# The opening of a two-layer kernel, ordered by token halves

## What was changed

VectorE measures tiles 0 and 1 and normalises them, then measures tiles 2 and 3, splits the first half's turned tokens and normalises the second half. ScalarE rounds the first weight piece and the first half's tokens before it takes the second half's deviations, and copies the first half plain before it rounds the second half's tokens. TensorE turns tiles 0 and 1, does the first values product, turns tile 2, runs the first router call, and turns tile 3. GpSimd's weight remainders wait for two normalised tiles instead of four. The warm-up has 12 matmuls instead of 15; 7 more follow tile 1 (2 before), and 2 follow tile 3 as before.

```diff
-WARM_UP, WARM_TURN = 15, (0, 2, 0, 2)
+WARM_UP, WARM_TURN = 12, (0, 7, 0, 2)
...
             keep_warm(WARM_UP, out_ps)
-            turn_tokens(0, range(TT))
+            turn_tokens(0, (0, 1))
             values(0, [0])
+            turn_tokens(0, (2,))
             router(0, rw0, LOG0, (0, 1))
+            turn_tokens(0, (3,))
             values(0, [1])
             router(0, rw0, LOG0, (2, 3))
             project(0, 0)
...
             deviations(0, 0)
+            split_hi(0)
+            tokens_high(0, 0)
             deviations(0, 1)
-            split_hi(0)
             split_hi(1)
-            tokens_high(0, 0)
+            tokens_plain(0, 0)
             tokens_high(0, 1)
-            tokens_plain(0, 0)
             tokens_plain(0, 1)
             split_hi(2)
             v_high(0, [0])
...
-                for t in range(TT):
-                    dve.wait_ge(tok_loaded[t], 16)
-                    measure(0, t)
                 for n in range(HALVES):
+                    for t in (2 * n, 2 * n + 1):
+                        dve.wait_ge(tok_loaded[t], 16)
+                        measure(0, t)
+                    if n:
+                        tokens_low(0, 0)
                     normalise(0, n)
-                for n in range(HALVES):
-                    tokens_low(0, n)
+                tokens_low(0, 1)
...
-            pool.wait_ge(tok_normed, TT)
+            pool.wait_ge(tok_normed, TT // 2)
             for p in range(6):
                 split_lo(p)
```

## The program it belongs to

```python
xn = layernorm(x)                       # over 256 channels
v = xn @ Wv; q = xn @ Wq; k = xn @ Wk   # 8 kv heads, 16 query heads, 128 wide
log_g = log_sigmoid(6.906768 + xn @ Wg) # decay, cumulated over tokens
a = causal((q k / sqrt(128)) ** 2 * exp(G_t - G_s)); y = (a @ v) / sum(a)
s = y @ Wc + bc
x = x + s * silu(experts(xn, router = sigmoid(xn @ Wr + br)))
# then a second layer of the same frame: gated mixer, 16 experts
```

## Baseline

| | before |
|---|---|
| median of 3 runs, us | 372.7 (371.55 to 395.89) |
| the profiled execution's own time, us | 370.83 |
| its span, slowest core, us | 369.1 (cores 366.4 to 369.1) |
| granted TensorE clock, cores | 0.996 to 0.999 |
| busy: PE, DVE, ACT, POOL | 96%, 68%, 64%, 56% |
| chain that ended last | PE 70%, DVE 9%, DMA 7%, ACT 7%, POOL 4% |

### Its profile

The page is one execution under the profiler, slowest core; times in us unless marked ns, Lnnn a source line. Parts: engine busy times, 40 slices in busy tenths (PEclk is TensorE's granted clock), DMA queues, the critical chain, the costliest instruction groups (busy, mean ns, idle before and its releaser), DMA issues.

```text
span 369.1 us, 5888 instructions; the slowest of 8 cores (366.4 to 369.1 us)
## 1 busy us (share of the span) xinstructions
PE 355.5 (96%) x2055; PEld 313.7 (85%) x2055; DVE 251.7 (68%) x464; ACT 236.6 (64%) x440; POOL 205.2 (56%) x187
## 2 busy tenths in 40 slices
PE   7999999999999999999999999999999999999993
PEld 6768888899999999999999889988998768888882
DVE  3494489978697977777675667576557859835443
ACT  2556898888888786747666567564858444645431
POOL 1633757847465666607777788771324555647521
PEclk9999999999999999999999999999999999999998
DMA  6324320311212101183877687964202276565101
GB/s 163 84 106 115 70 75 28 101 71 30 59 30 57 59 0 31 18 216 118 226 203 193 184 194 189 215 165 129 87 1 87 56 260 154 162 141 164 79 0 57
DMA packets 17676, 40.41 MB, mean 109 GB/s; under 512 B 2576, under 2 KB 3568, under 8 KB 17648
## 3 DMA queue, kind: packets, MB, share of 16 engines
q1 hardware_dynamic: 17648, 40.05, 40.6%
HBM read 39.40 MB, written 0.64 MB: 108 GB/s over the span
## 4 chain that ended last, share of the span: by engine, by line
PE 70%; DVE 9%; DMA 7%; ACT 7%; POOL 4%; issue 2%; SPq 1%; DVEq 0%; POOLq 0%; ACTq 0%
PE ring_ps L114 12%; PE ring_ps L115 11%; PE ring_ps L116 11%; PE acc_ps L114 5%; PE acc_ps L116 5%; PE acc_ps L115 5%; DMA w_raw<-in_w_e 3%; PE acc_ps L595 3%; PE one_ps L602 3%; PE acc_ps L578 3%; PE one_ps L586 3%; PE one_ps L114 2%; PE acc_ps L577 2%; PE one_ps L116 2%; PE one_ps L115 2%
## 5 line engine op out<-in xcount | busy, mean ns | idle before, releaser
L1586 POOL TENSOR_TENSOR w_lo<-w_raw,w_hi 128x512 fp32r<-128x512 f32 (+1 forms) x44 | 69.9, 1593 | 40.1 <-ACT w_hi L872 31.3
L114 PE MATMUL ring_ps<-xn_hi,w_hi 128*128 128x512 f32 (+1 forms) x184 | 72.2, 393 | 1.4 <-DVE scratch L1405 0.9
L1607 POOL TENSOR_TENSOR a_lo<-scratch,a_hi 128x512 fp32r<-128x512 f32 (+2 forms) x48 | 55.6, 1178 | 29.2 <-ACT scratch L931 29.2
L115 PE MATMUL ring_ps<-xn_lo,w_hi 128*128 128x512 f32 (+1 forms) x184 | 70.3, 382 | 0.0
L116 PE MATMUL ring_ps<-xn_hi,w_lo 128*128 128x512 f32 (+1 forms) x184 | 70.1, 381 | 0.0
L1618 POOL TENSOR_TENSOR scratch<-scratch 128x512 f32<-128x512 f32 x32 | 44.1, 1379 | 26.2 <-ACT scratch L962 26.1
L872 ACT ACTIVATE w_hi<-w_raw 128x512 fp32r<-128x512 f32 (+1 forms) x58 | 42.1, 729 | 3.7 <-DMA w_raw<-in_w_e 3.3
L114 PEld LDWEIGHTS ring_ps<-xn_hi,w_hi 128*128 128x128 f32 x184 | 34.7, 189 | 7.7 <-DVE scratch L1405 1.3
L116 PEld LDWEIGHTS ring_ps<-xn_hi,w_lo 128*128 128x128 f32 x184 | 34.6, 188 | 7.0
L1341 DVE TENSOR_TENSOR ring_ps<-ring_ps,scratch 128x512 f32<-128x512 f32 (+2 forms) x48 | 28.4, 604 | 17.6 <-PE ring_ps L116 15.0
L115 PEld LDWEIGHTS ring_ps<-xn_lo,w_hi 128*128 128x128 f32 x184 | 34.8, 189 | 4.9 <-issue 0.2
(11 more groups left out here) (274 smaller groups left out, 976.0 us busy)
## 6 DMA issues: line engine op xcount, KB each, us to landing
w_raw<-in_w_e SPq DMA_DIRECT2D x34, 256.0 KB, 4.6
scratch<-gates SPq DMA_DIRECT2D x16, 512.0 KB, 6.2
w_raw<-in_w_e SPq DMA_DIRECT2D x20, 384.0 KB, 3.8
v_hi<-gates SPq DMA_DIRECT2D x8, 512.0 KB, 6.5
w_raw<-in_w_qk SPq DMA_DIRECT2D x8, 384.0 KB, 5.2
wc_raw<-in_w_c SPq DMA_DIRECT2D x8, 256.0 KB, 2.7
scratch<-g_rows SPq DMA_DIRECT2D x7, 256.0 KB, 4.5
w_raw<-in_w_v SPq DMA_DIRECT2D x4, 256.0 KB, 4.2
```

Of the source, the lines that this page charges most:

```text
L114: pe.matmul(out, w_hi, x_hi, start=first, stop=False)
L115: pe.matmul(out, w_hi, x_lo, start=False, stop=False)
L1586: pool.tensor_tensor(w_tile(w_lo, p), w_raw[:, p % RAW_SLOTS, 0:width], w_tile(w_hi, p).bitcast(F32), ALU.subtract).then_inc(w_lo_pool, 1)
L1607: pool.tensor_tensor(a_lo[:, at:at + width], att[:, at:at + width], a_hi[:, at:at + width].bitcast(F32), ALU.subtract).then_inc(a_ready, 1)
```

## Forecast, written ahead of the run

TensorE was taken to bound the kernel (96% busy). A 0.6 us later project(0, 0) less 0.5 us of pauses came to about nothing on 371 to 372.7 us: forecast 372.0 us, range 370.0 to 374.2 us.

## Timing with the edit

Change in run time: +0.58%.

In the comparison the changed kernel takes 1.0058 times as long as before, 95% interval 1.0035 to 1.0082: about 2.2 us on the 372.3 us of before. The median over all its executions, 390.33 us, is no measure of the change, since 13 of its 22 executions, and one of the 22 of before, ran with one die or more at a lower clock. The profiled execution took 373.29 us.

What follows compares the result with a forecast made beforehand.

Steps and rivals of the forecast that it cites:

- The chain through the late qk piece: ScalarE to GpSimd: first qk weights rounded at about 15.2 us, 2 us later; remainder ends near 17.9 instead of 15.9.
- The base it was set against: Start of project(0, 0) on TensorE: 17.25 us before the change, about 0.6 us later after it.
- the gain that I gave the first values product: On TensorE, with GpSimd's remainders done near 10.8 us: the product ends near 12 us, 2.5 us earlier.
- The routing: Ahead of project(0, 0): done 1.2 us earlier, though project(0, 0) still waits for GpSimd's remainder.
- The pause behind the second router call: On TensorE before project(0, 0): it waits for GpSimd's remainder of the qk weights and starts about 0.6 us later.
- The earlier gate chain: Behind project(0, 0): can remove some of TensorE's 0.7 us of pauses, entered in the sum as 0.5 us won.
- The late load of the second head's weights: Slot freed 2 us later, load after 22 us, ScalarE waits, TensorE loses 2 to 3 us more: 375 us.

## Looking back

### Why the prediction was wrong

**The main cause.** The change put tile 3's turn behind the first values product and the first router call, and the rounding of the first qk weights stands on ScalarE behind the copies of that tile. The weights were rounded at 15.28 instead of 11.52 us on core 7, and the first projection started at 18.08 instead of 15.87 us in the mean of the cores. With that one rounding moved ahead of the second half's copies, the projection started at 16.35 us and the small matmuls behind the first head's projections, the decay sums, came at 24.56 instead of 26.57 us (23.44 before the change). The mean span of the cores was then 1.2 us above before, where the change as it is lay 3.0 us above on another chip; the ratios of the times were 1.0046 and 1.010. With tile 3 also turned ahead of the router call, two warm-up matmuls less and GpSimd's third remainder held back until all four tiles are normalised, the ratio was 1.0005.

**The chain through the late qk piece: right.** I had the first projection wait for GpSimd's remainder (the low part) of the first qk weights until about 17.9 us. It started at 18.05 us on the slowest core, with the rounding at 15.28 us where I had 15.2.

**The base it was set against: wrong, and this is the step that failed.** I set the delay of the projection at 0.6 us, against a start of 17.25 us before, from the slowest core's trace. On that core the last token tile was measured from 7.66 us; on the seven others from 5.8 to 6.4 us, and their projection started at 15.4 to 16.0 us. Before, the opening follows the tile's arrival, with the projection 9.6 us behind it on every core; after, the first values product starts behind the first weights (rounded from 7.46 us on core 7) and the warm-up (done near 7.6 us), and two cores with the last tile at 5.92 and 6.72 us start the projection at the same 18.05 us. So the delay is 2.2 us in the mean of the cores, and the gain that I gave the first values product, 2.5 us, is 0.64 us on core 7 (second weight piece taken up at 11.15 instead of 11.79 us). The routing, which I had done 1.2 us earlier, was done 0.7 us later on that core (16.59 instead of 15.85 us).

**The pause behind the second router call: the wait seen, its effect on the clock missed.** I had TensorE wait for the remainder, and priced only the wait. Behind 1.47 us of idleness the granted clock fell from 1.00 to 0.50 (from 2.4 to 1.2 GHz) on five of eight cores, for about 3 us, at some 0.8 us each. With the pause filled by six warm-up matmuls the clock stayed at 1.00 on all cores, the decay sums came at 25.65 instead of 26.57 us and the ratio was 1.0061; the change as it is had 1.010 on another chip. The Trainium skill, "TensorE: Matmul & The Clock Gate", section "Part 1: The HAM clock gate", says that the throttled clock is the default and that activity releases it, and that the point at which a cold engine is released varies from run to run. The fall varies too in this trace: the same pause of 1.47 us met all eight cores, and three kept their clock.

**The earlier gate chain (VectorE's work on the routing scores) gives back 0.5 us: wrong.** From the projection to the decay sums the cores took 7.57 us before and 8.49 us after, in the mean: 0.9 us more. A core at full clock took 7.83 us, and the rest is the low clock on five cores and a late load on one. On core 7 the chain did begin 0.8 us ahead of the projection, where it began 0.2 us behind it before the change. But GpSimd's remainders ran while VectorE began it, and one small step took 1.21 instead of 0.19 us, which used the lead up. With the qk piece rounded early it took 8.2 us at full clock: there a step of 0.18 us took 0.82 us, and a matmul waited 0.83 instead of 0.22 us for VectorE.

**The late load of the second head's weights: named as the way to slower, and priced too high.** I had TensorE lose 2 to 3 us more where that load lands after 22 us and ScalarE stands before it. It was issued at 18.02 instead of 14.30 us on core 7. On core 0 ScalarE stood 2.42 us for it, and the decay sums came 1.0 us later than on core 5, which also kept its clock. On core 7 the wait was 0.92 us, behind a projection that the low clock had slowed anyway; how far the two losses overlap there, no run shows.

**The forecast.** 0.6 us of delay less 0.5 us of pauses was called nothing. In the traces the two terms were 2.2 and 0.9 us, both a loss, 3.1 us at the decay sums. The time grew by 2.2 us by the first ratio, which is 374.4 us on the 372.3 us of before, just above my upper end of 374.2 us. A change within 2% was right.

### What to carry to other kernels

Read a delay on every core before it becomes a term of the sum: the slowest core's trace may be late in just the stretch that the change touches, for a load that landed late on that core alone, and a new delay is then measured against too late a start. When the work is split into halves, follow each in-order queue: an instruction that used to stand behind two early ones may now stand behind the latest of all, and here moving one weight rounding back took the loss of mean span from 3.0 to 1.2 us (on two chips). A new pause on TensorE costs its length and sometimes its clock as well; filler matmuls that move no other work show how much of it is the clock.

### What the runs showed of the hardware

- GpSimd holds up some instructions of VectorE. Two normalising instructions took 0.73 to 0.74 us with GpSimd idle, 1.50 us with one of its remainders under way and 3.03 us when three ran back to back; VectorE was done only after GpSimd (at 12.95 against 12.80 us in the last case). The Trainium skill, "SBUF — State Buffer", section "Who interferes with whom", describes a port pair that both share, which whoever comes first keeps for a whole instruction while the other stands, and counts `tensor_scalar` on VectorE among those that can use it. The trace agrees, down to `tensor_scalar` steps of 128 x 32 elements: 0.18 against 0.82 us.
- The granted clock fell to 0.50 behind a pause of 1.47 us on some cores and not on others. In the kernel that turned all tiles together it fell behind pauses of 2.72 and 2.73 us on two cores, and stayed at 1.00 behind pauses of 1.49 to 2.26 us on the six others. So the length of the pause alone does not tell it.
- The same load lands at different times on the eight cores: before the change, in one execution, the last token tile was measured from 5.77 us on one core and from 7.66 us on another.
